# Deep cross network on one core: contiguous spreads, ten split groups, later low sums, six copies of x

### Which function is being tuned?

```python
# e: (512 samples, 39 fields, 16), float32, gathered from 39 tables
x0 = xk = e
for W, b in ((w0, b0), (w1, b1), (w2, b2)):      # (39, 39, 128), (39, 64, 128), (39, 64, 128)
    z = relu(einsum('bhd,bkd,hks->bsd', x0, xk, W) + b[None, :, None])
    xk, rest = z[:, :64], z[:, 64:]              # the last layer keeps all 128 rows as rest
    direct.append(rest)
logit = concat(direct, axis=1).sum(-1)           # (512, 256)
h = relu(concat([logit, dense_ctx], 1) @ W_top1 + b_top1)     # 272 -> 512
y = relu(h @ W_top2 + b_top2) @ W_top3                        # 512 -> 256 -> 1
```

### What was edited?

A row of `spread` on a partition now holds fields that lie behind one another in DRAM, so that each partition's part of a load is one contiguous piece; the host orders the weights to match. Layer 2 splits 4 groups instead of 5 and layer 1 and 0 the same as before (10 in all), chunk 0 is split too, and no group's low part is on VectorE (ON_DVE is empty). TensorE does the low products of a split group after the next group; HRING goes from 3 to 4, EARLY from 7 to 6 (4 in iteration 15). A layer's output is copied to x by six ScalarE instructions instead of eight (two 64 partitions high, four of 32). Gathers come in bunches, two chunks of them at the start instead of three. All weights are loaded ahead of the first chunk, the parts to be split into room of `spread` and `prod`; `spread0` of chunk 0 comes in two pieces; TensorE waits for all weights before its first matmul.

```diff
-HRING = 3
-
-EARLY = 7
-PIECES = ((0, 3), (3, 7), (7, 10))
-SPLIT = {"L0": (1,), "L2": (0, 2, 4, 6, 8), "L1": (1, 3, 5, 7, 9)}
+HRING = 4
+
+EARLY = 6
+LAST_EARLY = 4
+RELU0_AFTER = (2, 2, 4)
+PIECES = ((0, 3), (3, 6), (6, 10))
+SPLIT = {"L0": (1,), "L2": (1, 3, 6, 8), "L1": (1, 3, 5, 7, 9)}
+ON_DVE = {}
+FIRST_GATHERS = {("L1", 1): 3, ("L1", 4): 3, ("L1", 7): 4}
+GATHERS_AFTER = {("L0", 0): 2, ("L2", 1): 4, ("L1", 2): 2, ("L2", 6): 2}
...
+def early_of(i):
+    return LAST_EARLY if i == NCH - 1 else EARLY
...
+        out.append((i - 1, "L2", range(early)))
     if i < NCH:
-        out += [(i, "L1", g) for g in range(G1)]
+        out.append((i, "L1", range(G1)))
     if i >= 1:
-        out += [(i - 1, "L2", g) for g in range(EARLY, G1)]
+        out.append((i - 1, "L2", range(early, G1)))
...
+def finish_order(kind, gs):
+
+    out = []
+    for g in gs:
+        if g not in SPLIT[kind]:
+            out.append(g)
+        if g - 1 in gs and g - 1 in SPLIT[kind]:
+            out.append(g - 1)
+    if gs[-1] in SPLIT[kind]:
+        out.append(gs[-1])
+    return out
...
-        w0m_sb = sb("w0m_sb", [R0, T0, S])
-        w1_sb = sb("w1_sb", [P, 2 * G1, S])
-        w2_sb = sb("w2_sb", [P, 2 * G1, S])
+        w1_sb = sb("w1_sb", [P, 2 * len(whole("L1")), S])
+        w2_sb = sb("w2_sb", [P, 2 * len(whole("L2")), S])
...
+        w1_part = spread[:, 1, 0:n1, :].rearrange("p g n -> p (g n)")[:, 0:wide1]
+        w2_part = spread[:, 1, n1:n1 + n2, :].rearrange("p g n -> p (g n)")[:, 0:wide2]
...
+        w0_mirror = prod[0:R0, 0, :, :].rearrange("p k n -> p (k n)")[:, 0:T0 * S]
...
-            def load_spread0(c):
+                for j in range(DPT):
+                    sp.dma_start(x0base[j * F:(j + 1) * F, :], bass.AP(row.tensor, row.offset, [[N, F], [1, N]])
+                                 ).then_inc(base_in, 16)
+
+            def load_spread0(c, at, end, done):
 
                 if c >= 1:
                     sp.wait_ge(prod_done, NUMBER[c - 1, "L0", G0 - 1])
                 for j in range(DPT):
-                    many = len(range(j, DELTAS, DPT))
-                    row = x0_dram[c, j:j + 1, 0:1]
-                    src = bass.AP(row.tensor, row.offset, [[N, F], [DPT * N, many], [1, N]])
-                    sp.dma_start(spread0[j * F:(j + 1) * F, 0:many, :], src).then_inc(spread0_in, 16)
+                    many = min(end, DELTAS - j * T0) - at
+                    row = x0_dram[c, j * T0 + at:j * T0 + at + 1, 0:1]
+                    src = bass.AP(row.tensor, row.offset, [[N, F], [1, many * N]])
+                    sp.dma_start(spread0[j * F:(j + 1) * F, at:at + many, :].rearrange("p t n -> p (t n)"), src
+                                 ).then_inc(done, 16)
...
+                if c == 1 and p == 0:
+                    sp.wait_ge(low_w_ready, 3)
...
-                for q in (0, 2, 1, 3):
-                    many = len(range(FPT * at + q, min(F, FPT * end), FPT))
-                    row = x0_dram[c, FPT * at + q:FPT * at + q + 1, 0:1]
-                    src = bass.AP(row.tensor, row.offset, [[0, QUAD], [FPT * N, many], [1, N]])
-                    sp.dma_start(spread[q * QUAD:(q + 1) * QUAD, c % 2, at:at + many, :], src
-                                 ).then_inc(spread_in[p][c % 2], 16)
+                for q in range(FPT):
+                    many = min(end, F - q * G1) - at
+                    row = x0_dram[c, q * G1 + at:q * G1 + at + 1, 0:1]
+                    src = bass.AP(row.tensor, row.offset, [[0, QUAD], [1, many * N]])
+                    sp.dma_start(spread[q * QUAD:(q + 1) * QUAD, c % 2, at:at + many, :].rearrange("p g n -> p (g n)"),
+                                 src).then_inc(spread_in[p][c % 2], 16)
...
+            sp.dma_start(w1_part, w1_split).then_inc(w1_in, 16)
+            sp.dma_start(w2_part, w2_split).then_inc(w2_in, 16)
             sp.dma_start(w1_sb[:, :, :], w1).then_inc(w1_in, 16)
+            sp.dma_start(w2_sb[:, :, :], w2).then_inc(w2_in, 16)
             store_x0(0)
             load_base(0)
-            load_spread0(0)
+            load_spread0(0, 0, 2, spread0_first)
+            load_spread0(0, 2, T0, spread0_in)
...
-            for c in range(GBUF):
+            for c in range(2):
                 for j in range(GAT):
                     gather(c, j)
-            for i in range(1, NCH + 1):
+            for i in range(NCH + 1):
...
-                    if x in SPLIT_NUMBER:
-                        take_low(*x)
-                        if ahead:
-                            gather(*ahead.pop(0))
+                for c, kind, gs in stages_of(i):
+                    for g in gs:
+                        if (c, kind, g) in POOL_NUMBER:
+                            take_low(c, kind, g)
+                        for _ in range(gathers_after(i, kind, g)):
+                            if ahead:
+                                gather(*ahead.pop(0))
...
-            def copies(to, z, layer, kk, ready):
-
-                src = z[kk * QUAD:(kk + 1) * QUAD, :]
-                bias = bias_sb[kk * QUAD:(kk + 1) * QUAD, layer:layer + 1]
-                for q in range(FPT):
-                    act.activation(to[q * QUAD:(q + 1) * QUAD, kk, :], src, ACT.Relu, bias=bias).then_inc(ready, 1)
+            def copies(to, z, layer, tile, ready):
+
+                if tile == 0:
+                    parts = [(0, HALF, 0), (HALF, S, 0)]
+                else:
+                    parts = [(q * QUAD, (q + 1) * QUAD, (q + 1) % 2 * QUAD) for q in range(FPT)]
+                for at, end, k in parts:
+                    act.activation(to[at:end, tile, :], z[k:k + end - at, :], ACT.Relu,
+                                   bias=bias_sb[k:k + end - at, layer:layer + 1]).then_inc(ready, 1)
...
+            for i in range(NCH + 1):
...
+                if i >= 1:
+                    for part in range(3):
+                        relu1(i - 1, part)
+                if i == NCH:
+                    relu2(NCH - 2)
+                for c, kind, gs in stages_of(i):
+                    for g in gs:
+                        if (c, kind, g) in SPLIT_NUMBER:
+                            take_high(c, kind, g)
+                        if kind == "L0" and g == G0 - 1 and i >= 2:
+                            relu2(i - 2)
+                        if kind == "L2" and i < NCH:
+                            for part in range(3):
+                                if g == RELU0_AFTER[part]:
+                                    relu0(i, part)
+                        if kind == "L1" and g == 3 and i + 1 < NCH:
                             take_base(i + 1)
...
+            def sum_stage(c, kind, gs):
+
+                closing = stage_end(c, kind)
+                if gs[0] == 0 and c >= 1:
                     pe.wait_ge({"L0": r0_ready, "L1": r1_ready, "L2": r2_ready}[kind], c)
-                rows, k = shape_of(kind, g)
-                opens, closes = g == 0, g == (G0 if kind == "L0" else G1) - 1
-                if (c, kind, g) not in SPLIT_NUMBER:
-                    pe.wait_ge(prod_done, NUMBER[c, kind, g])
-                    for j in range(k):
-                        last = pe.matmul(z[:, :], w[0:rows, place(kind, g) + j, :],
-                                         prod[0:rows, slot(c, kind, g), j, :],
-                                         start=opens and j == 0, stop=closes and j == k - 1)
-                else:
-                    n, h = SPLIT_NUMBER[c, kind, g], split_slot(c, kind, g)
-                    at = 2 * SPLIT[kind].index(g)
-                    pe.wait_ge(high_ready, n)
-                    for j in range(k):
-                        for v in (high_w, low_w):
-                            pe.matmul(z[:, :], v[kind][0:rows, at + j, :], high[0:rows, h, j, :],
-                                      start=opens and j == 0 and v is high_w, stop=False)
-                    pe.wait_ge(pool_low, n)
-                    for j in range(k):
-                        last = pe.matmul(z[:, :], high_w[kind][0:rows, at + j, :], low[0:rows, h, j, :],
-                                         start=False, stop=closes and j == k - 1)
-                last.then_inc(mm_done, 1)
-
-            pe.wait_ge(w0_folded, 1)
-            for g in range(G0):
-                sum_group(0, "L0", g)
-            pe.wait_ge(w1_in, 16)
-            for g in range(G1):
-                sum_group(0, "L1", g)
+                for g in gs:
+                    if g in SPLIT[kind]:
+                        sum_high(c, kind, g)
+                    else:
+                        sum_whole(c, kind, g, DONE[c, kind, g] == closing)
+                    if g - 1 in gs and g - 1 in SPLIT[kind]:
+                        sum_low(c, kind, g - 1, DONE[c, kind, g - 1] == closing)
+                if gs[-1] in SPLIT[kind]:
+                    sum_low(c, kind, gs[-1], DONE[c, kind, gs[-1]] == closing)
...
+            pe.wait_ge(w1_in, 32)
+            pe.wait_ge(w2_in, 32)
```

(191 more changed lines are left out.)

65 lines of the change are left out of this document (34 added, 31 removed).

### What did one profiled run look like?

How to read it: one execution, slowest core, us unless ns; L and a number is a source line. 1 busy time by engine, 2 the same in 40 slices (tenths; PEclk the granted TensorE clock), 3 DMA queues, 4 the chain that set the end, 5 groups by cost and what they waited for, 6 DMA issues and landing times.

```text
span 722.8 us, 5764 instructions
## 1 busy us (share of the span) xinstructions
PE 650.5 (90%) x1888; PEld 349.8 (48%) x1888; DVE 454.6 (63%) x420; ACT 392.1 (54%) x501; POOL 558.4 (77%) x335
## 2 busy tenths in 40 slices
PE   0047899999999999999999999999999999999998
PEld 0013355545555555555555555555555555555553
DVE  0037484866858584857759584848668585858440
ACT  1003474738385565748384755747383856656522
POOL 6720298898989898998989898998989897858450
PEclk9997999999999999999999999999999999999989
DMA  4897966838455473928376463929284564710000
GB/s 128 133 193 127 187 133 133 163 87 153 101 112 113 99 145 71 174 59 165 84 131 121 91 125 82 166 59 185 62 150 103 113 115 103 137 40 1 0 1 0
DMA packets 76469, 78.57 MB, mean 109 GB/s; under 512 B 38395, under 2 KB 41339, under 8 KB 76182
## 3 DMA queue, kind: packets, MB, share of 16 engines
q1 hardware_dynamic: 71318, 76.91, 53.0%
q0 software_dynamic: 5120, 1.29, 2.2%
HBM read 76.23 MB, written 1.94 MB: 108 GB/s over the span
## 4 chain that ended last, share of the span: by engine, by line
POOL 55%; ACT 16%; PE 16%; issue 8%; DMA 4%; DVE 1%; SPq 0%; ACTq 0%; DVEq 0%
POOL low L295 40%; POOL gat L284 15%; ACT x L345 9%; PE z L521 9%; ACT high L337 5%; PE z L534 3%; DMA spread<-x_rows 3%; PE z L530 2%; ACT r L368 1%; ACT r L375 1%; DVE prod L459 1%; PE x L573 0%; PE z L573 0%; DMA x_rows<-gat 0%; DMA gat<-table_dram,index 0%
## 5 line engine op out<-in xcount | busy, mean ns | idle before, releaser
L295 POOL TENSOR_TENSOR low<-prod,high 128x1024 fp32r<-128x1024 f32 (+2 forms) x170 | 404.7, 2383 | 106.8 <-ACT high L337 104.7
L459 DVE TENSOR_TENSOR prod<-spread,x 128x1024 f32<-128x1024 f32 (+1 forms) x320 | 367.3, 1214 | 162.1 <-ACT x L345 162.1
L521 PE MATMUL z<-prod,w_sb 128*128 128x512 f32 (+3 forms) x824 | 390.1, 603 | 52.2 <-DVE prod L445 45.4
L337 ACT ACTIVATE high<-prod 128x1024 fp32r<-128x1024 f32 (+2 forms) x170 | 179.3, 1055 | 143.1 <-DVE prod L459 88.3
L521 PEld LDWEIGHTS z<-prod,w_sb 128*128 128x128 f32 (+3 forms) x824 | 158.4, 193 | 188.5 <-issue 171.9
L345 ACT ACTIVATE x<-z,bias_sb 32x512 f32<-32x512 f32 x256 | 164.9, 644 | 123.6 <-PE z L534 87.2
L530 PE MATMUL z<-high,high_w_L 128*128 128x512 f32 (+2 forms) x340 | 202.4, 595 | 0.3 <-ACT high L337 0.3
L284 POOL DMA_INDIRECT gat<-table_dram,index x160 | 153.1, 957 | 29.5 <-issue 26.2
L534 PE MATMUL z<-low,high_w_L 128*128 128x512 f32 (+2 forms) x340 | 119.8, 434 | 17.6 <-POOL low L295 9.3
L530 PE MATMUL z<-high,low_w_L 128*128 128x512 f32 (+2 forms) x340 | 134.4, 395 | 0.0
L445 DVE TENSOR_TENSOR prod<-spread,base 117x1024 f32<-117x1024 f32 x64 | 67.3, 1082 | 71.5 <-DMA spread<-x_rows 36.8
(11 more groups left out here) (37 smaller groups left out, 38.9 us busy)
## 6 DMA issues: line engine op xcount, KB each, us to landing
spread<-x_rows SPq DMA_DIRECT2D x112, 192.0 KB, 8.9
spread<-x_rows SPq DMA_DIRECT2D x32, 546.0 KB
spread<-x_rows SPq DMA_DIRECT2D x64, 256.0 KB, 10.5
spread<-x_rows SPq DMA_DIRECT2D x16, 468.0 KB
x0base<-x_rows SPq DMA_DIRECT2D x16, 234.0 KB
w_sb<-w_dram SPq DMA_DIRECT2D x2, 1280.0 KB, 14.2
gat<-table_dram,index POOLq DMA_INDIRECT x160, 5.6
spread<-x_rows SPq DMA_DIRECT2D x16, 128.0 KB, 4.1
```

Of the source, the lines that this page charges most:

```text
L295: pool.tensor_tensor(low[0:rows, h, 0:k, :], prod[0:rows, slot(c, kind, g), 0:k, :], high[0:rows, h, 0:k, :].bitcast(F32), ALU.subtract).t ...
L337: act.activation(high[0:rows, split_slot(c, kind, g), 0:k, :], prod[0:rows, slot(c, kind, g), 0:k, :], ACT.Copy).then_inc(high_ready, 1)
L459: dve.tensor_tensor(prod[0:rows, slot(c, kind, g), :, :], spread[0:rows, c % 2, g, :].unsqueeze(1).to_broadcast([rows, k, N]), x[0:rows, : ...
L521: last = pe.matmul(z[:, :], w[0:rows, place(kind, g) + j, :], prod[0:rows, slot(c, kind, g), j, :], start=opens and j == 0, stop=closes an ...
```

### How long did it take before?

| | before |
|---|---|
| median of 3 runs | 723.44 us |
| profiled execution, its time / its span | 724.64 us / 722.8 us |
| PE busy | 650.5 us (90%) |
| POOL busy | 558.4 us (77%) |
| VectorE (DVE) busy | 454.6 us (63%) |
| ScalarE (ACT) busy | 392.1 us (54%) |
| chain that ended last, POOL / ACT / PE | 55% / 16% / 16% |
| split groups in an iteration | 11 of 24 |

### What was expected?

The prediction took POOL to pace the steady stretch at 40.0 us an iteration, with TensorE next at 37.1 after the change. Its sum was 723.4 - 32 (steady) - 17 (start) - 7 (end) = 667; it said 665 us, range 652 to 684.

### Did it help?

Run time went down by 4.4%.

The changed kernel took 691.61 us (median of 4 runs, 691.47 to 692.77) against 723.87 us of the kernel before on the same chip: a ratio of 0.9564, 95% interval 0.954 to 0.9587. The profiled execution has a span of 689.7 us, against 722.8. The forecast was 665 us with a range of 652 to 684, so the gain was 32 us where 58 had been expected.

A forecast was written before the change was run, and what follows sets the result against it.

The forecast's parts named there:

- What sets the pace in the steady stretch: Steady iterations, 300 to 620 us: POOL paced the kernel before at 40.0 us each, while TensorE needed 36.8 us.
- The term of 32 us: Steady stretch: 13 iterations gain 2.5 us each, reaching 37.5 us; the last two were already near 37.3 us.
- Why that gain comes: Steady stretch: one low less brings POOL to about 37.6 us; later low sums, fourth buffer, fewer copies hide most waits.
- The start: Chunk 0: first product near 31 us instead of 42.5, iteration 1 begins near 63 instead of 80: 17 us gained.
- The end: Last layer 2: TensorE stood some 5 us, next four records took twice 1.72 us; some 7 us go.
- The strongest other way: Stage ends: later low sums and gather bunches hold PE, over 4 us per iteration, start gain lost: about 730 us; slower 0.02.

### Why was the prediction wrong?

A high and a low are here the fp32r high part of a split group, made by ScalarE, and its low part, made by POOL. A ring is a chain of work that leads from one mark of an iteration to the same mark of the next, so its length is the least that an iteration can take.

**What sets the pace in the steady stretch: right.** The prediction said that POOL and not TensorE paced the kernel before, at 40.0 us an iteration, and that TensorE needs about 37. (Its parts for POOL add up to 40.4 us; ten gathers an iteration were counted, and the stretch that it read has 76 in eight iterations. The last two iterations, put near 37.3 us, took 37.8 each.) After the change an iteration takes 37.65 us with TensorE on the chain (77% of the span, POOL 5%); 37.5 had been forecast. The term of 32 us measured 32.5 us over 14 iterations, nearly the whole gain.

**Why that gain comes: wrong.** The step read POOL's pace as its sum of work. It took 2.4 us of the 2.5 us an iteration from one low less, and let the later low sums, the fourth buffer and the fewer copies only hide waits. With ten instead of eleven split groups and nothing else changed, the kernel before took 723.42 us against 723.52; with eleven in the changed kernel it took 690.65 us against 691.61. The removed low lay behind the end of layer 1. What paced the kernel was a ring: copies behind layer 1 and one high (8.7 us), nine lows and eight gathers on POOL (30.6), the last low products (0.8), 40.1 us in all. POOL's idle time was inside the ring, not slack to be used. That 37.5 us came near the measured 37.65 is therefore in part luck: TensorE's 37.1 us bounded it rightly from below, but the low that it was worked out from gave nothing.

**The main cause of the measured outcome** is that order of work: the rings through POOL are opened until TensorE's 37.1 us plus 0.5 are left. It takes several parts at once. Six groups of layer 2 ahead of layer 1 instead of seven (EARLY), with groups 1 and 3 split among them, leave seven lows and six gathers in the ring above instead of nine and eight: an estimate of 24 us (7 x 2.39 + 6 x 1.25, the spacing of the gathers in a bunch) instead of 30.6. With the low sums put back right behind the high ones the changed kernel took 716.37 us (39.17 us an iteration): the low of layer 2's group 3, made late by layer 0's copies, then stops TensorE once an iteration. With the gathers put back one behind each low it took 704.84 us (38.6 us an iteration): from layer 0's copies over eight lows and seven gathers to the end of layer 0 is then a ring of 38.56 us. In the changed kernel four of the gathers run while POOL would wait for layer 0's copies anyway.

Parts like these, put into the kernel before, gained nothing, against 723.3 to 723.8 us: later sums with a fourth buffer took 727.06 us, ten splits with two of them behind layer 1 727.91, these two together 740.18, bunched gathers 764.02. The choice of layer 2's split groups does not make the gain: with the five of the kernel before the changed kernel took 690.65 us. What the six copies, EARLY, the fourth buffer alone and the contiguous spreads are worth was not measured; no wait ended on a DMA from 300 to 620 us in either kernel. No run builds the gain up from the kernel before.

**The start: wrong, 17 us forecast, 1.1 measured.** The first product did come earlier (29.20 us, forecast 31), but the second waited for the rest of spread0 until 37.42. Then the 6.5 us of lead at layer 0's copies went in layer 1 of chunk 0, which the prediction had counted as limited by loads. It is now split, and the ten gathers of chunk 2, formerly issued at the start, stand between its five lows: POOL took 23.9 us for them. With those gathers at the start the changed kernel took 682.83 us, 8.8 us less, and the five lows took 11.75 us. This is the largest single reason found for the 26.6 us by which 665 us was missed. Another 2 us of them had no step at all: the prediction's sum was 667. Even with the gathers at the start, layer 1's copies began at 71.62 us, where the prediction had 63; there the second product waited until 36.10 us for its load, and TensorE's granted clock was 0.57 from 44 to 60 us. How the rest is shared between the two is open.

**The end: wrong, 7 us forecast, a loss of 0.5 measured.** The step said that TensorE stood 5 us ahead of the last layer 2. It had four small matmuls (16 rows each, for the dense context) in that time; the trace of before shows TensorE waiting 0.66 us there for the low. The doubled time of the next records, 1.7 us, had been counted as part of what goes; it stayed (after the change four records took 3.17 us at that place). A wait of 1.3 us for the low of group 3 came in at layer 1 of the last chunk, where only four layer 2 groups cover the copies. TensorE's work also grew by 0.33 us for each group no longer split.

**The strongest other way,** that bunches of four gathers hold TensorE and the kernel ends at about 730 us, did not come: no matmul of the changed kernel waits for a low from 300 to 620 us. It is what happened in the kernel before with bunched gathers alone (3.85 us of waiting, 764.02 us).

The Trainium skill, page Perfetto Trace Analysis, section Identifying the Most-Contended Engine, says that the engine with the highest occupancy is the one to improve first, with other measures for TensorE. From 300 to 620 us before, POOL was busy 281.85 of 320 us, 88%, the highest but for TensorE, and taking a low off it changed nothing; so for an engine inside a ring this case's runs do not agree with that rule. The Trainium skill, page Perfetto Trace Analysis, section Optimization Strategy, says to find the gaps and what signals end them; here that row was the wait for ScalarE's high, 18.5 us from 300 to 580 us, and it led to the ring.

A low took POOL 2382 ns and a product of the same 128 x 1024 took VectorE 1214 ns. The Trainium skill, page GPSIMD Engine Reference, section Engine selection, puts a two-input elementwise operation on GpSimd at about twice VectorE's time. The trace agrees, with a ratio of 1.96.

### What carries over to other kernels?

Before a busy engine is relieved, follow the chain once around, from one mark of an iteration to the same mark of the next, and count only the work that stands inside it; here the low outside that ring, and the two that left one ring to join another, were worth nothing. Look for the second ring too, and for what covers each wait once the first is open: bunched side work alone lost 41 us and a delayed consumer alone gained nothing, yet the changed kernel lost 13 us without the one and 25 us without the other. When side work (here the gathers) is moved out of the steady loop's way, see where the first iteration puts it.

### What did the runs show of the hardware?

Not expected: TensorE's granted clock fell while it was busy without a gap. In the changed kernel it fell in the two windows behind the four small matmuls of 16 rows (650.60 to 654.22 us by the chain); the columns are window, its length, busy time of PE, PEld, DVE, ACT and POOL, the granted clock, DMA share and GB/s.

```profile
652.00:654.00 2.00, 2.00 (x6) 0.66 (x4) 2.00 (x3) 1.21 (x2) 1.66 (x1) 1.00 0.00 0
654.00:656.00 2.00, 2.00 (x4) 0.91 (x4) 2.00 (x3) 0.54 (x1) 2.00 (x2) 0.69 0.00 0
656.00:658.00 2.00, 2.00 (x4) 1.00 (x3) 1.14 (x2) 0.52 (x1) 2.00 (x2) 0.50 0.00 0
```

A granted clock of 0.50 is the lower level, 1.2 GHz. The kernel before shows the same behind the same matmuls (0.50 from 688 to 692 us), there with a wait of 0.66 us as well, and so does the changed kernel with chunk 2's gathers at the start (0.50 from 650 to 652 us, the small matmuls from 644.69 us). Whether the small matmuls are the cause was not tried.
